# First attention of a gated cross-attention kernel: scores and both mixes made adjacent, fewer pipeline turns, input normalisation on Pool

## The chip, the cores and the metric

The kernel runs on one core of a Trainium2 chip. The metric is the device time of one execution in microseconds (us), lower is better. The engines are TensorE (PE, with its weight loads PEld), VectorE (DVE), ScalarE (ACT), Pool (POOL, GpSimd) and SyncE (SP), each working through its own queue in order and waiting for the others on semaphores. A mean granted TensorE clock of 0.97 of the full 2.4 GHz was recorded in the profiled execution.

## The reference

Two layers, each of a cross-attention and a feed-forward part, act on x of (32, 64, 128), which is 2048 rows or 16 tiles of 128 rows (two sequences of 64 in each). What the change touches is the first attention alone:

```
lat = layernorm(layernorm(x)); ctx = layernorm(ctx)      # affine w, b each
q   = lat @ Wq;  k, v = [ctx; lat] @ Wkv                 # 8 heads of 64
q   = l2norm(q) * q_scale;  k = l2norm(k) * k_scale
p   = softmax(8 * q @ k.T, masked)                       # per sequence, 64 queries, 128 keys
y   = layernorm((p @ v) @ Wo) ;  x = x + tanh(g) * y
```

Behind it follow a mixture of 16 experts with a shared feed-forward part, a second attention with 16 heads of 8, and a feed-forward part with quantised activations. All arithmetic of the first attention is float32.

## The kernel before

`first_half` writes one queue for each engine by hand. The 16 tiles run through a software pipeline: a loop over turns `s` (`TURNS`, 2 to 22), in which each engine's queue calls small functions for tile `s`, `s - 1`, and so on down to `s - 7`. The order of those calls in each queue is the schedule; waits on semaphores are in the functions. Tiles 0 and 1 are started by straight code ahead of the loop.

What happens to a tile `t`, with the engine in brackets:

- `normalise` (VectorE, into `xn`), `xT` (TensorE, transposes into bank `p_x`), `affine` (ScalarE, into `kvT`), `replace_masked` (VectorE).
- `project(0)`, `project(1)`, `project(2)` (TensorE, queries and the keys of both sequences, into banks `p_q`, `p_y`, `p_k`), `square` (ScalarE), `reduce` (VectorE, sums of squares per head), `inverse_norm` (Pool, a power of -1/2 of 128x8), `scale` (VectorE). `project_v` (TensorE, into `p_x`) and `values` (ScalarE) make the values.
- `turn_queries` and `turn_keys` (TensorE, transposes; the keys of sequence b into bank `p_m[b]`), `queries_out` and `keys_out` (ScalarE).
- `scores` (TensorE, 16 matmuls on 64x64 parts of the array, into `p_s`), `row_max` and `shift` (VectorE), `exp` (ScalarE), `probs_T` (TensorE, into `p_m[a]`), `probs_out` (ScalarE), `mix` (TensorE, 8 matmuls for each a on 128x64 parts, into `p_m[a]`).
- `attend` (VectorE, a reciprocal and a multiplication for each a: the division by the softmax sum), `att_T` (TensorE, into `p_k`), `att_out` (ScalarE), `out_proj` (TensorE, into `p_y`).
- `read_output` (VectorE), `out_norm` and `add_bias` (Pool), `write_output` (VectorE, the new rows of `xs`), then `row_stats`, `row_moments` (VectorE), `inverse_root` (Pool) and `next_input` (VectorE) for the norm of the next part.

All eight banks of PSUM are in use and shared between the steps, so that many waits say that a bank has been read. Those on which the steps below rest: `att_T(t)` waits for `scaled` of tile t + 2 (`scale(t + 2, 2)` reads `p_k`), and `probs_T(t, 1)` for `kT_ready` of tile t + 1 (`keys_out(t + 1, 1)` reads `p_m[1]`).

The row sums of the inputs come in three groups of tiles (0 and 1, 2 to 5, 6 to 15): `row_sums` and `group_moments` on VectorE, `inverse_roots` on Pool. The third group's are done at the ends of turns 3 and 4, and its roots in turn 5. VectorE's 32x32 transposes of expert weights stand in turns 8 to 15.

## Time and profile before

| | |
|---|---|
| Median of 3 runs | 406.14 us (405.77 to 408.43) |
| The profiled execution: its time | 406.96 us |
| The profiled execution: span of its trace | 404.5 us |
| PE busy (matmuls) | 371.9 us, 92% |
| PEld busy (weight loads) | 274.4 us, 68% |
| DVE busy | 323.2 us, 80% |
| ACT busy | 258.3 us, 64% |
| POOL busy | 221.4 us, 55% |

In the span's slices of 10 us, PE shows nine tenths or more from the third to the twenty-seventh; the first attention fills the first 190 us, the experts follow to about 265 us, and the second attention and last part fill the rest. A timeline row gives the start in us from the span's start, the length in us, the engine, the line of the kernel, the operation with the tile it writes and those it reads, the shapes and how many operations are merged in the row. Behind it, in brackets, stands the time the engine sat idle before it and what ended that. Since matmuls are pipelined and their ends are modelled, what a block of matmuls costs TensorE is read from its start to the start of the next block. Operations of the other engines overlap by about 0.1 us too.

### The profile page before, as it was taken

How to read it: one execution, taken by the hardware profiler on the slowest of the kernel's cores; microseconds unless marked ns; L12 is line 12 of the kernel's file. 1: busy time of each engine (PE TensorE's matmuls, PEld its weight loads, DVE VectorE, ACT ScalarE, POOL GpSimd, SP SyncE). 2: the span in 40 equal slices, each digit the busy share in tenths (PEclk: the TensorE clock that was granted, in tenths of full speed). 3: DMA queues.
4: the chain of work that ended last, by engine and by line, in shares of the span. 5: the costliest groups of instructions: out<-in, count | busy, mean ns of one | idle time of the engine just before them, and what ended most of it. 6: DMA issues, size and time to landing. Idle time of an engine off the chain costs nothing. (4 is left out here: it accounts for less than half of the span.)

```text
span 404.5 us, 10543 instructions
## 1 busy us (share of the span) xinstructions
PE 371.9 (92%) x3599; PEld 274.4 (68%) x3612; DVE 323.2 (80%) x911; ACT 258.3 (64%) x514; POOL 221.4 (55%) x388
## 2 busy tenths in 40 slices
PE   7799999999999999999999999999799888886675
PEld 7356766676666666678756888787577777765464
DVE  4889999899989989888482888464647888887896
ACT  2578767777777777776654222345357777777784
POOL 4574577766666666663231000076438888877760
PEclk9999999999999999999999999999769999999689
DMA  5979999900000000000000000000000000000003
GB/s 152 258 145 115 138 128 125 93 2 2 2 2 1 2 2 2 2 0 5 0 2 0 2 0 2 1 2 2 0 2 2 2 2 4 2 2 2 2 13 92
DMA packets 61283, 13.27 MB, mean 33 GB/s; under 512 B 51488, under 2 KB 60592, under 8 KB 61232
## 3 DMA queue, kind: packets, MB, share of 16 engines
q1 hardware_dynamic: 59776, 11.94, 21.4%
q10 hardware_dynamic: 1328, 0.66, 0.6%
q8 instruction: 30, 0.49, 0.5%
q14 instruction: 21, 0.17, 0.2%
q0 software_dynamic: 128, 0.00, 0.0%
HBM read 11.55 MB, written 1.05 MB: 31 GB/s over the span
## 5 line engine op out<-in xcount | busy, mean ns | idle before, releaser
L398 POOL TENSOR_TENSOR a_rn<-a_ssq,neghalf 128x8 f32<-128x8 f32 x48 | 79.0, 1655 | 29.1 <-DVE a_ssq L999 24.5
L999 DVE TENSOR_REDUCE a_ssq<-q_home 128x8 f32<-128x512 f32 x48 | 32.3, 673 | 6.5 <-ACT q_home L784 6.4
L90 POOL TENSOR_TENSOR nrow<-mrow 128x2 f32<-128x2 f32 x32 | 6.3, 198 | 55.8 <-DVE mrow L86 55.5
L487 PE MATMUL a_x<-wkv_a,a_kvT 128*128 128x512 f32 x64 | 34.5, 621 | 0.9 <-ACT kv_home L790 0.8
L790 ACT ACTIVATE kv_home<-a_x,maskcol 128x512 f32<-128x512 f32 x32 | 21.9, 684 | 18.4 <-PE a_x L487 18.4
L1346 POOL TENSOR_TENSOR b_k<-b_ksb,quad 128x256 f32<-128x256 f32 x32 | 19.0, 614 | 15.5 <-ACT b_ksb L1697 15.5
L1861 DVE TENSOR_REDUCE b_mx<-b_s 128x16 f32<-128x1024 f32 x16 | 19.6, 1224 | 6.3 <-PE b_s L1504 6.3
L414 POOL TENSOR_TENSOR a_yr<-a_ymv,eps_row 128x1 f32<-128x1 f32 x16 | 3.1, 191 | 37.8 <-DVE a_ymv L1042 37.8
L1018 DVE TENSOR_REDUCE a_mx<-a_s 128x4 f32<-128x512 f32 x32 | 21.9, 685 | 2.0 <-PE a_s L513 1.9
L802 ACT ACTIVATE kv_home<-a_m,cols 128x512 f32<-128x512 f32 x32 | 22.0, 686 | 0.8 <-PE a_m L501 0.6
L532 PE MATMUL a_m<-kv_home,p_home 128*64 128x65 f32 x512 | 22.0, 228 | 0.3 <-ACT p_home L812 0.3
L513 PEld LDWEIGHTS a_s<-kv_home,q_home 64*64 64x64 f32 x512 | 13.9, 132 | 12.1 <-issue 12.1
L1025 DVE TENSOR_TENSOR p_home<-a_s,a_mx 128x512 f32<-128x512 f32 x32 | 21.8, 682 | 0.0
L523 PEld LDWEIGHTS a_m<-ident,p_home 128*128 128x128 f32 x128 | 14.6, 140 | 10.2 <-issue 10.0
L501 PEld LDWEIGHTS a_m<-ident,q_home 128*128 128x128 f32 x128 | 15.3, 140 | 9.2 <-issue 7.9
L532 PEld LDWEIGHTS a_m<-kv_home,p_home 128*64 128x64 f32 x512 | 17.7, 137 | 5.5 <-issue 5.5
L812 ACT COPY p_home<-a_m 128x512 f32<-128x512 f32 x32 | 18.7, 586 | 4.0 <-PE a_m L523 4.0
L551 PEld LDWEIGHTS a_y<-wo_a,p_home 128*128 128x128 f32 x128 | 16.6, 191 | 6.4 <-issue 6.2
L92 POOL TENSOR_TENSOR nrow<-nrow,neghalf 128x1 f32<-128x1 f32 x32 | 18.8, 588 | 2.5
L523 PE MATMUL a_m<-ident,p_home 128*128 128x128 f32 x128 | 20.1, 280 | 0.0
L807 ACT ACTIVATE p_home<-p_home 128x512 f32<-128x512 f32 x32 | 19.9, 622 | 0.3 <-DVE p_home L1025 0.3
L501 PE MATMUL a_m<-ident,q_home 128*128 128x128 f32 x128 | 19.3, 273 | 0.4 <-DVE q_home L1011 0.4
(294 smaller groups left out, 1150.7 us busy)
## 6 DMA issues: line engine op xcount, KB each, us to landing
w_gu<-in_L_ffn_Wg_dram SPq DMA_DIRECT2D x4, 512.0 KB, 9.2
w_gu<-in_L_ffn_Wu_dram SPq DMA_DIRECT2D x4, 512.0 KB, 11.2
w_d<-in_L_ffn_Wd_dram SPq DMA_DIRECT2D x8, 256.0 KB, 8.5
out_dram<-xs SPq DMA_DIRECT2D x8, 128.0 KB, 1.8
xs<-in_x_dram SPq DMA_DIRECT2D x1, 640.0 KB, 11.2
cs<-in_ctx_dram SPq DMA_DIRECT2D x1, 640.0 KB, 11.2
wkv_a<-in_L_xattn_Wkv_dram SPq DMA_DIRECT2D x1, 512.0 KB, 7.5
nat<-in_L_ffn_w_dram SPq DMA_DIRECT2D x2, 256.0 KB, 3.1
```

The source lines that it names most:

```text
L398: nc.gpsimd.tensor_tensor(rn[:, tp, i, :], ssq[:, tp, i, :], neghalf[:, 0:H0], ALU.pow)\
L487: nc.tensor.matmul(p_x[:], kvT[:, tp, b * 2 * S:(b + 1) * 2 * S], wkv_a[:, INNER:2 * INNER], start=True, stop=True).then_inc(vproj_done, 1)
L501: last = nc.tensor.transpose(p_m[b][:, h * P:(h + 1) * P], kn[:, b, h * P:(h + 1) * P], ident[:])
L523: last = nc.tensor.transpose(p_m[a][:, h * P:(h + 1) * P], pr[:, a, h, :], ident[:])
L532: last = nc.tensor.matmul(p_m[a][b * S:(b + 1) * S, h * W:(h + 1) * W], prT[:, a, h, b * S:(b + 1) * S], vaug[:, tp, b, 2 * h + a, :], sta ...
L790: nc.scalar.activation(vaug[:, tp, b, :, 0:DH0], p_x[:].rearrange("p (h d) -> p h d", h=H0), ACT.Copy, scale=maskcol[:, 2 * t + b:2 * t + ...
L802: nc.scalar.activation(kT[:, tp, b, :, :], p_m[b][:].rearrange("p (h k) -> p h k", h=HP), ACT.Copy, scale=cols[:, 4:5]).then_inc(kT_ready, 1)
L807: nc.scalar.activation(pr[:, a], pr[:, a], ACT.Exp).then_inc(exped, 1)
L999: nc.vector.tensor_reduce(ssq[:, tp, i, :], sq[:, i, :].rearrange("p (h d) -> p h d", h=H0), AX.X, ALU.add).then_inc(reduced, 1)
L1018: nc.vector.tensor_reduce(mx[:, a, :], p_s[a][:].rearrange("p (h k) -> p h k", h=HP), AX.X, ALU.max)\
L1025: nc.vector.tensor_tensor(pr[:, a], s3, mx[:, a, :].unsqueeze(2).to_broadcast([P, HP, P]), ALU.subtract).then_inc(shifted, 1)
L1861: nc.vector.tensor_reduce(mx[:, tp], s4, AX.X, ALU.max).then_inc(maxed, 1)
```

## The change

The tiles pass through the same operations with the same operands. What moves:

- **TensorE**: `probs_T(s - 2, 1)`, `xT(s + 1)`, `scores(s - 1)` and both halves of `mix(s - 2)` close a turn. Before, `probs_T(s - 3, 1)` and `mix(s - 3)` opened it, with `xT(s)` and `turn_queries(s - 1)` between them.
- **ScalarE**: `affine(s + 1)` ends a turn; `values(s - 1, 1)` comes ahead of `att_out`, and `exp(s - 2, 1)` and `square(s, 1)` ahead of `keys_out(s - 1, 1)`.
- **VectorE**: `reduce(s)` and `scale(s, 0)` move into the turn of their own tile; both `attend` come ahead of `shift(s - 2, 0)`; `write_output` follows `read_output` in the same turn, and `next_input` one turn after that.
- **Pool** makes `normalise` from tile 2 on, one turn ahead. The moments hold the mean's negative, so that both engines add.
- `TURNS` ends at NT + 4 instead of NT + 6 (turns 2 to 20).

TensorE, one turn before, from the first key projection on (`a_m` are the banks `p_m`, `a_s` those of the scores, `a_q` the queries', `a_x` the inputs' and values'):

```order
L523 MATMUL a_m<-ident,p_home 128x128 x4
L478 MATMUL a_k<-wkv_a,a_kvT 128x512
L513 MATMUL a_s<-kv_home,q_home 64x128 x16
L523 MATMUL a_m<-ident,p_home 128x128 x4
L459 MATMUL a_x<-ident,p_home 128x128
L460 MATMUL a_x<-ident,p_home 128x128
L532 MATMUL a_m<-kv_home,p_home 64x65 x8
L493 MATMUL a_q<-ident,q_home 128x128 x4
L532 MATMUL a_m<-kv_home,p_home 64x65 x8
L487 MATMUL a_x<-wkv_a,a_kvT 128x512
```

The same stretch now, to the next turn's query transposes:

```order
L495 MATMUL a_y<-wkv_a,a_kvT 128x512
L540 MATMUL a_m<-ident,p_home 128x128 x4
L495 MATMUL a_k<-wkv_a,a_kvT 128x512
L540 MATMUL a_m<-ident,p_home 128x128 x4
L476 MATMUL a_x<-ident,p_home 128x128
L477 MATMUL a_x<-ident,p_home 128x128
L530 MATMUL a_s<-kv_home,q_home 64x128 x16
L549 MATMUL a_m<-kv_home,p_home 64x65 x16
L510 MATMUL a_q<-ident,q_home 128x128 x4
```

The second `probs_T` has moved ahead of the scores, and the two mixes follow the scores directly.

ScalarE before, from `keys_out(s - 1, 0)` on:

```order
L802 ACTIVATE kv_home<-a_m,cols 128x512
L817 COPY p_home<-a_k 128x512
L802 ACTIVATE kv_home<-a_m,cols 128x512
L784 ACTIVATE q_home<-a_y 128x512
L807 ACTIVATE p_home<-p_home 128x512
L790 ACTIVATE kv_home<-a_x,maskcol 128x8x64
L812 COPY p_home<-a_m 128x512
L784 ACTIVATE q_home<-a_k 128x512
L812 COPY p_home<-a_m 128x512
```

ScalarE now, from the same operation on:

```order
L818 ACTIVATE kv_home<-a_m,cols 128x512
L806 ACTIVATE kv_home<-a_x,maskcol 128x8x64
L833 COPY p_home<-a_k 128x512
L823 ACTIVATE p_home<-p_home 128x512
L800 ACTIVATE q_home<-a_y 128x512
L818 ACTIVATE kv_home<-a_m,cols 128x512
L828 COPY p_home<-a_m 128x512
L800 ACTIVATE q_home<-a_k 128x512
L828 COPY p_home<-a_m 128x512
```

The second `keys_out` (the later ACTIVATE of `kv_home<-a_m,cols`) now stands behind the exponential and the square of the first key projection.

VectorE before, around the first `row_max` of a turn (`a_ssq` is `reduce`'s result, `a_mx` `row_max`'s, `a_rsum` the reciprocals of `attend`):

```order
L999 TENSOR_REDUCE a_ssq<-q_home 128x8
L1058 SCALAR_TENSOR_TENSOR xs<-p_home,a_yr 128x128
L1011 SCALAR_TENSOR_TENSOR q_home<-a_rn,a_q 128x512
L1018 TENSOR_REDUCE a_mx<-a_s 128x4
L999 TENSOR_REDUCE a_ssq<-q_home 128x8
L1011 SCALAR_TENSOR_TENSOR q_home<-a_rn,a_y 128x512
L1025 TENSOR_TENSOR p_home<-a_s,a_mx 128x512
L1031 RECIPROCAL a_rsum<-a_m 128x4
L1034 TENSOR_TENSOR p_home<-a_m,a_rsum 128x4x64
L1031 RECIPROCAL a_rsum<-a_m 128x4
L1034 TENSOR_TENSOR p_home<-a_m,a_rsum 128x4x64
L993 COPY_PREDICATED a_kvT<-masked,a_kvT 128x2x64
```

VectorE now, from the first `row_max` to `scale(s - 1, 2)`:

```order
L1034 TENSOR_REDUCE a_mx<-a_s 128x4
L1027 SCALAR_TENSOR_TENSOR q_home<-a_rn,a_y 128x512
L1034 TENSOR_REDUCE a_mx<-a_s 128x4
L1047 RECIPROCAL a_rsum<-a_m 128x4
L1050 TENSOR_TENSOR p_home<-a_m,a_rsum 128x4x64
L1047 RECIPROCAL a_rsum<-a_m 128x4
L1050 TENSOR_TENSOR p_home<-a_m,a_rsum 128x4x64
L1041 TENSOR_TENSOR p_home<-a_s,a_mx 128x512
L1057 BN_STATS a_yst<-a_y 128x6
L1058 BN_AGGR a_ymv<-a_yst 128x2
L1060 SCALAR_TENSOR_TENSOR p_home<-a_y,a_ymv,rows 128x128
L1027 SCALAR_TENSOR_TENSOR q_home<-a_rn,a_k 128x512
```

Both `row_max`, both `attend`, one `shift` and `read_output` now stand between the scores and the last `scale`.

The diff, without blank lines:

```diff
--- before.py
+++ after.py
@@ -369,7 +369,7 @@
-        TURNS = range(2, NT + 7)
+        TURNS = range(2, NT + 5)
         @block.gpsimd
         def _(pool):
@@ -415,24 +415,41 @@
                 pool.wait_ge(y_rstd, 2 * t + 1)
                 nc.gpsimd.tensor_tensor(yr[:, tp, :], yr[:, tp, :], neghalf[:, 0:1], ALU.pow).then_inc(y_rstd, 1)
+            def normalise(t, tp):
+                wait(pool, xT_done, t - 1 if t > 2 else t)
+                nc.gpsimd.tensor_scalar(xn[:, tp, 0, :], cs[:, t, :], moments[:, 0, t, 0:1], moments[:, 0, t, 1:2],
+                                        ALU.add, ALU.mult)
+                nc.gpsimd.tensor_scalar(xn[:, tp, 1, :], xs[:, t, :], moments[:, 1, t, 0:1], moments[:, 1, t, 1:2],
+                                        ALU.add, ALU.mult).then_inc(xn_ready, 1)
+
             inverse_roots(0)
             for i in range(3):
                 inverse_norm(0, 0, i)
             inverse_roots(1)
+            pool.wait_ge(norms_ready, 2)
+            normalise(2, 0)
+            inverse_norm(1, 1, 0)
+            inverse_norm(1, 1, 1)
             for s in TURNS:
+                if exists(s - 1, NT):
+                    inverse_norm(s - 1, (s - 1) % 2, 2)
+                if s == 5:
+                    inverse_roots(2)
+                    pool.wait_ge(norms_ready, 3)
+                if exists(s + 1, NT):
+                    normalise(s + 1, (s + 1) % 2)
+                if exists(s - 2, NT):
+                    weigh(s - 2, s % 2)
                 if exists(s - 4, NT):
                     add_bias(s - 4, s % 2)
-                if exists(s - 1, NT):
-                    for i in range(3):
-                        inverse_norm(s - 1, (s - 1) % 2, i)
-                if exists(s - 2, NT):
-                    weigh(s - 2, s % 2)
-                if s == 5:
-                    inverse_roots(2)
-                if exists(s - 6, NT):
-                    inverse_root(pool, s - 6).then_inc(root_ready, 1)
                 if exists(s - 4, NT):
                     out_norm(s - 4, s % 2)
+                if exists(s, NT):
+                    inverse_norm(s, s % 2, 0)
+                if exists(s - 5, NT):
+                    inverse_root(pool, s - 5).then_inc(root_ready, 1)
+                if exists(s, NT):
+                    inverse_norm(s, s % 2, 1)
                 if s == 10:
                     pool.wait_ge(late_in, LATE)
                     pool.wait_ge(gate_done, 1)
@@ -647,19 +664,11 @@
             project(1, 1, 1)
             turn_keys(0, 1)
             project(1, 1, 2)
+            xT(2, 0)
             scores(0, 0)
             for s in TURNS:
-                if exists(s - 3, NT):
-                    probs_T(s - 3, 1)
-                if exists(s, NT):
-                    xT(s, s % 2)
-                if exists(s - 3, NT):
-                    mix(s - 3, (s - 3) % 2, 0)
                 if exists(s - 1, NT):
                     turn_queries(s - 1, (s - 1) % 2)
-                if exists(s - 3, NT):
-                    mix(s - 3, (s - 3) % 2, 1)
-                if exists(s - 1, NT):
                     project_v(s - 1, (s - 1) % 2, 0)
                 if exists(s - 4, NT):
                     out_proj(s - 4)
@@ -678,8 +687,15 @@
                     probs_T(s - 2, 0)
                 if exists(s, NT):
                     project(s, s % 2, 2)
+                if exists(s - 2, NT):
+                    probs_T(s - 2, 1)
+                if exists(s + 1, NT):
+                    xT(s + 1, (s + 1) % 2)
                 if exists(s - 1, NT):
                     scores(s - 1, (s - 1) % 2)
+                if exists(s - 2, NT):
+                    mix(s - 2, s % 2, 0)
+                    mix(s - 2, s % 2, 1)
                 if s == NT + 1:
                     pe.wait_ge(late_in, LATE)
                     pe.wait_ge(qT_ready, NT)
@@ -848,36 +864,36 @@
             square(1, 1, 1)
             keys_out(0, 0, 1)
             square(1, 1, 2)
+            affine(2, 0)
             for s in TURNS:
-                if exists(s, NT):
-                    affine(s, s % 2)
-                if s == 2:
-                    open_gates()
                 if exists(s - 1, NT):
                     queries_out(s - 1, (s - 1) % 2)
                     values(s - 1, (s - 1) % 2, 0)
                 if exists(s - 2, NT):
                     exp(s - 2, 0)
+                if s == 2:
+                    open_gates()
                 if exists(s, NT):
                     square(s, s % 2, 0)
                 if exists(s - 1, NT):
                     keys_out(s - 1, (s - 1) % 2, 0)
+                    values(s - 1, (s - 1) % 2, 1)
                 if exists(s - 3, NT):
                     att_out(s - 3)
+                if exists(s - 2, NT):
+                    exp(s - 2, 1)
+                if exists(s, NT):
+                    square(s, s % 2, 1)
                 if exists(s - 1, NT):
                     keys_out(s - 1, (s - 1) % 2, 1)
-                if exists(s, NT):
-                    square(s, s % 2, 1)
-                if exists(s - 2, NT):
-                    exp(s - 2, 1)
-                if exists(s - 1, NT):
-                    values(s - 1, (s - 1) % 2, 1)
                 if exists(s - 2, NT):
                     probs_out(s - 2, 0)
                 if exists(s, NT):
                     square(s, s % 2, 2)
                 if exists(s - 2, NT):
                     probs_out(s - 2, 1)
+                if exists(s + 1, NT):
+                    affine(s + 1, (s + 1) % 2)
                 if s == NT + 1:
                     act.wait_ge(weights_turned, 1)
                     nc.scalar.copy(ws_t[:, 0:4, :].rearrange("p i k -> p (i k)"), p_q[:]).then_inc(weights_out, 1)
@@ -940,7 +956,7 @@
                 nc.vector.tensor_tensor(m_sum, stats[:, :, r, 1], stats[:, :, r, 4], ALU.add)
                 nc.vector.tensor_tensor(var, stats[:, :, r, 2], stats[:, :, r, 5], ALU.add)
                 moment(nc.vector.tensor_tensor(m_dif, stats[:, :, r, 1], stats[:, :, r, 4], ALU.subtract))
-                nc.vector.tensor_scalar(moments[:, :, r, 0], m_sum, 0.5, None, ALU.mult)
+                nc.vector.tensor_scalar(moments[:, :, r, 0], m_sum, -0.5, None, ALU.mult)
                 moment(nc.vector.scalar_tensor_tensor(m_dif, m_dif, 0.25, m_dif, ALU.mult, ALU.mult))
                 moment(nc.vector.scalar_tensor_tensor(var, var, 1.0 / D, m_dif, ALU.mult, ALU.add))
@@ -980,9 +996,9 @@
             def normalise(t, tp):
                 wait(dve, xT_done, t - 1)
                 nc.vector.tensor_scalar(xn[:, tp, 0, :], cs[:, t, :], moments[:, 0, t, 0:1], moments[:, 0, t, 1:2],
-                                        ALU.subtract, ALU.mult)
+                                        ALU.add, ALU.mult)
                 nc.vector.tensor_scalar(xn[:, tp, 1, :], xs[:, t, :], moments[:, 1, t, 0:1], moments[:, 1, t, 1:2],
-                                        ALU.subtract, ALU.mult).then_inc(xn_ready, 1)
+                                        ALU.add, ALU.mult).then_inc(xn_ready, 1)
             def replace_masked(t, tp):
@@ -1118,46 +1134,48 @@
             group_moments(1, last)
             scale(0, 0, 2)
             later = sum(GROUPS[2]) // 2
+            reduce(1, 1, 0)
+            reduce(1, 1, 1)
+            scale(1, 1, 0)
+            reduce(1, 1, 2)
             for s in TURNS:
-                if exists(s - 1, NT):
-                    reduce(s - 1, (s - 1) % 2, 0)
-                if exists(s, NT):
-                    for i, (first, _) in enumerate(GROUPS):
-                        if s == first:
-                            dve.wait_ge(norms_ready, i + 1)
-                    normalise(s, s % 2)
-                if exists(s - 1, NT):
-                    reduce(s - 1, (s - 1) % 2, 1)
-                if exists(s - 5, NT):
-                    write_output(s - 5, (s - 5) % 2)
-                if exists(s - 1, NT):
-                    scale(s - 1, (s - 1) % 2, 0)
                 if exists(s - 2, NT):
                     row_max(s - 2, 0)
                 if exists(s - 1, NT):
-                    reduce(s - 1, (s - 1) % 2, 2)
                     scale(s - 1, (s - 1) % 2, 1)
                 if exists(s - 2, NT):
-                    shift(s - 2, 0)
+                    row_max(s - 2, 1)
                 if exists(s - 3, NT):
                     attend(s - 3, 0)
                     attend(s - 3, 1)
+                if exists(s - 2, NT):
+                    shift(s - 2, 0)
+                if exists(s - 4, NT):
+                    read_output(s - 4, s % 2)
+                if exists(s - 1, NT):
+                    scale(s - 1, (s - 1) % 2, 2)
                 if exists(s, NT):
                     replace_masked(s, s % 2)
-                if exists(s - 2, NT):
-                    row_max(s - 2, 1)
-                if exists(s - 1, NT):
-                    scale(s - 1, (s - 1) % 2, 2)
-                if exists(s - 7, NT):
-                    next_input(s - 7)
+                    reduce(s, s % 2, 0)
                 if exists(s - 2, NT):
                     shift(s - 2, 1)
                 if exists(s - 5, NT):
                     row_stats(dve, s - 5, (s - 5) % 2, x_new)
+                    row_moments(dve, s - 5, (s - 5) % 2)
+                if s == NT + 4:
+                    product(0)
+                if NT - 8 <= s < NT:
+                    dve.wait_ge(w_in, 16 * 16)
+                    turn_expert(nc, weights, (s - (NT - 8)) // 2, (s % 2,))
+                if exists(s, NT):
+                    scale(s, s % 2, 0)
+                    reduce(s, s % 2, 1)
                 if exists(s - 4, NT):
-                    read_output(s - 4, s % 2)
+                    write_output(s - 4, s % 2)
                 if exists(s - 5, NT):
-                    row_moments(dve, s - 5, (s - 5) % 2)
+                    next_input(s - 5)
+                if exists(s, NT):
+                    reduce(s, s % 2, 2)
                 if s == 2:
                     gate_rows()
                 if s == 3:
@@ -1181,11 +1199,6 @@
                                                        apply_absolute_value=True)
                     last.then_inc(wsum_ready, 1)
-                if NT - 8 <= s < NT:
-                    dve.wait_ge(w_in, 16 * 16)
-                    turn_expert(nc, weights, (s - (NT - 8)) // 2, (s % 2,))
-                if s == NT + 5:
-                    product(0)
             step = Steps(dve, soft, 1)
             dve.wait_ge(logits_done, 1)
             lg = p_m1[:, 0:NT * E].rearrange("p (t e) -> p t e", e=E)
```

## Rows read from the trace of the kernel before

**Rows 1.** Timeline of TensorE (PE), one turn: start us, length us, engine, line, operation.
```profile
100.72 1.05 PE L551 MATMUL a_y<-wo_a,p_home 128*128 128x128 f32 x8
101.61 1.02 PE L478 MATMUL a_q<-wq_a,a_kvT 128*128 128x512 f32 x2
...
103.77 0.60 PE L542 MATMUL a_k<-ident,p_home 128*128 128x128 f32 x4
...
104.64 1.02 PE L478 MATMUL a_y<-wkv_a,a_kvT 128*128 128x512 f32 x2
...
105.94 1.02 PE L478 MATMUL a_k<-wkv_a,a_kvT 128*128 128x512 f32 x2
106.89 1.10 PE L513 MATMUL a_s<-kv_home,q_home 64*64 64x128 f32 x32
107.93 0.66 PE L523 MATMUL a_m<-ident,p_home 128*128 128x128 f32 x4
...
108.73 0.69 PE L532 MATMUL a_m<-kv_home,p_home 128*64 128x65 f32 x16
109.35 0.66 PE L493 MATMUL a_q<-ident,q_home 128*128 128x128 f32 x4
109.93 0.69 PE L532 MATMUL a_m<-kv_home,p_home 128*64 128x65 f32 x16
110.55 0.70 PE L487 MATMUL a_x<-wkv_a,a_kvT 128*128 128x512 f32 x1
```

**Rows 2.** Timeline of VectorE (DVE) in the same turn.
```profile
103.21 0.28 DVE L1041 BATCH_NORM_STATS2 a_yst<-a_y 128x6 f32<-128x128 f32 x1
...
104.01 0.17 DVE L86 BATCH_NORM_AGGREGATE mrow<-a_nst 128x2 f32<-128x6 f32 x1
...
105.31 0.34 DVE L984 TENSOR_SCALAR p_home<-xs,moments 128x128 f32<-128x128 f32 x1
...
108.06 0.69 DVE L1018 TENSOR_REDUCE a_mx<-a_s 128x4 f32<-128x512 f32 x1 [0.19 <-PE a_s L513]
108.67 0.67 DVE L999 TENSOR_REDUCE a_ssq<-q_home 128x8 f32<-128x512 f32 x1
...
110.46 0.17 DVE L1031 RECIPROCAL a_rsum<-a_m 128x4 f32<-128x4 f32 x1
...
111.01 0.17 DVE L1031 RECIPROCAL a_rsum<-a_m 128x4 f32<-128x4 f32 x1
```

**Rows 3.** Timeline of ScalarE (ACT) in the same turn.
```profile
104.89 0.69 ACT L802 ACTIVATE kv_home<-a_m,cols 128x512 f32<-128x512 f32 x1
105.70 0.60 ACT L784 ACTIVATE q_home<-a_y 128x512 f32<-128x512 f32 x1
106.19 0.62 ACT L807 ACTIVATE p_home<-p_home 128x512 f32<-128x512 f32 x1
```

**Rows 4.** Timeline of Pool: an inverse norm, and two tensor_scalar of 128x128.
```profile
105.22 1.68 POOL L398 TENSOR_TENSOR a_rn<-a_ssq,neghalf 128x8 f32<-128x8 f32 x1 [0.18 <-DVE a_ssq L999]
...
115.39 1.21 POOL L440 TENSOR_SCALAR rows<-rows,gates 128x128 f32<-128x128 f32 x2
```

**Rows 5.** Timelines of Pool, TensorE and VectorE, turns 1 to 6.
```profile
21.47 3.27 POOL L398 TENSOR_TENSOR a_rn<-a_ssq,neghalf 128x8 f32<-128x8 f32 x2 [0.39 <-DVE a_ssq L999]
...
34.09 1.12 PE L487 MATMUL a_x<-wkv_a,a_kvT 128*128 128x512 f32 x2
...
67.38 1.12 PE L487 MATMUL a_x<-wkv_a,a_kvT 128*128 128x512 f32 x2
...
48.39 1.06 DVE L933 BATCH_NORM_STATS2 a_stats<-xs 128x6 f32<-128x128 f32 x5
...
51.60 0.68 DVE L999 TENSOR_REDUCE a_ssq<-q_home 128x8 f32<-128x512 f32 x1
```

**Rows 6.** Timeline of TensorE, the end of the first attention.
```profile
175.20 1.12 PE L487 MATMUL a_x<-wkv_a,a_kvT 128*128 128x512 f32 x2
...
191.67 1.02 PE L596 MATMUL a_s<-xnT_all,ws_t 128*128 128x512 f32 x2
```

## The prediction

> **What bounds the kernel now.** I read the busy table first: TensorE 92%, VectorE 80%, ScalarE 64%, Pool 55%. The slices show TensorE full while the first attention runs, so I went to its timeline, then to the timelines of the engines it waits for. One turn there [rows 1] has no gap. The value projections of tiles 4 and 14 start at 67.38 and 175.20 [rows 5, 6]: ten turns at 10.78 us. So the turn is TensorE's own work, and a change helps only by shortening that work or hurts by making TensorE wait.
>
> A projection (128x512) takes 0.86 from start to start: 104.64 to 105.94 is a projection and four transposes, 103.77 to 104.64 is eight transposes (0.435 per four) [rows 1]. Where the array's tiling changes, starts lie further apart. The projection ahead of the scores takes 0.95 (0.09 more); the transposes between scores and first mix 0.80 instead of 0.655 (0.145, two changes); the query transposes between the mixes 0.58 instead of 0.435 (0.145, two changes). Five changes cost 0.38, 0.076 each; a turn has six.
>
> **The change, part by part.** I set 0 at the query transposes.
>
> *TensorE's order.* Scores and both mixes adjoin, so three changes are left: into the scores, from scores (64x64) to mixes (128x64), and out. I charge each 0.08, saving 0.24. Whether scores to mixes costs anything no row shows, since they never adjoin before; its bounds are 0 and the 0.145 that a way out plus a way in costs around the query transposes, and I take 0.08, the mean of the five. The Trainium skill, TensorEngine Tiling (Array Packing), Key Properties, says that changing the tiling mode, not merely the tile, drains TensorE; by it that third change is paid too, as in my sum, and taken as free the sum would be about 1 us lower. Places in the new turn: value projection 0.51, att_T 4.43 (3.05 from the output projection, 0.86 before it) [rows 1], second key transposes 4.87, first key projection 5.30, probs_T(0) 6.16, second key projection 6.60, probs_T(1) 7.46, xT 7.90, scores 8.20, mixes 9.32, end 10.54.
>
> *A new wait at probs_T(1).* It needs bank m1, hence keys_out(1), and ScalarE now makes square(1) ahead of keys_out(1). From the first key projection's start, ScalarE's square starts 1.06 later (104.64 to 105.70), the next operation 0.49 after that, keys_out lasts 0.69 [rows 1, 3], and a semaphore costs 0.04 (the projection ends 1.02 after its start, the square starts at 1.06). That is 2.28; TensorE has 0.86 + 0.435 + 0.86 = 2.16 of work. It waits 0.12, and restarting costs like a change (0.05 to 0.08): 0.18. Turn: 10.54 + 0.18 = 10.72, a gain of 0.06 only. Bounds: 0.24 if ScalarE is in time, a loss of 0.1 if it is later by its semaphore and an exponential.
>
> *VectorE's order.* It no longer normalises (two of 0.34, one in [rows 2]) and has less work than TensorE's turn, but from the scores on its chain is dense: row_max(0) starts 1.17 after the scores (106.89 to 108.06), then three 512-wide operations at 0.60, two attends at 0.55, shift(0) at 0.60, read_output 0.80, and scale(2), 0.68 long [rows 2]: 1.17 + 4.98 + 0.04 = 6.19. att_T waits for that scale since it writes bank k. TensorE gets there after 1.12 + 1.22 + 0.51 + 3.92 = 6.77. Room: 0.58. Ahead of row_max(0) VectorE idles some 0.38 (square(2) starts at 7.92 behind keys_out and a copy, reduce(2) 8.57 to 9.17; scores end for it at 9.55). In all 0.96. In steady turns this hides everything, the weight transposes too, which stand behind this chain.
>
> It does not hide the statistics of the third group. Ten bn_stats at a turn's end take 2.0 (two rows of five, 1.06 each), with the moments 3.2 (48.39 to 51.60) [rows 5]. They now stand directly ahead of the dense chain. The following turns lose 2.0 - 0.96 = 1.0 and 3.2 - 0.96 = 2.25. Turns 3 to 5 take 3 x 10.72 - 0.89 (no output projection in turn 3) + 3.25 = 34.5, against 33.29 before (34.09 to 67.38): **+1.2**. The two weight sums of turn 7 (1.2) cost 0.25 more. The third group's inverse roots on Pool fall behind the wait, and I cost them at nothing; without that cover they delay scale(0) and cost some 0.5.
>
> *Pool normalising.* A tensor_scalar of 128x128 takes 0.61 there [rows 4], so 1.2 per turn for the 0.5 taken from VectorE. Pool has room: 5.0 of inverse norms, 1.2, and about 2.5 of small work in 10.7, and xT needs the result six microseconds later. At the start it has no room: the two stand between the second group's roots and tile 1's inverse norms, which began at 21.47 [rows 5]. Roots end near 21.1, so the norms begin near 22.4, 0.9 later, and so do query scale and query transposes. Then probs_T(1) of tile 0 waits 0.5 for shift, exponential and keys. Against 0.4 of saved changes: **+1.0** at turn 3.
>
> *Turns 6 to 15.* Ten times -0.06, plus 0.25: **-0.35**.
>
> *The end.* One turn less depth shortens VectorE's part, yet TensorE still has scores, mix, att_T and output projection of tile 15 in series, and its fillers (weight and row transposes) stand behind that mix instead of between. From value projection (15) at 0: VectorE reaches scale(2) at 3.43, att_T 3.5, att_out 4.1, exp(1) 4.6, keys_out(1) 5.1, probs_T(1) 5.85, scores 6.4. From the scores at 0: row_max twice, attend twice, att_T 3.6, shift(0), exp, probs_T(0) 4.85, read_output, shift(1), exp, probs_T(1) 6.25, mixes 6.8 to 8.3, fillers to 9.3, output projection to 10.2, att_T and fillers to 11.5, last output projection, shared gate at 12.4. Together 18.8; before, 175.20 to 191.67 is 16.47 [rows 6]: **+2.3**. Bounds 0 and 3.5. Behind the gate nothing is moved but one product.
>
> **Sum:** 1.0 + 1.2 - 0.35 + 2.3 = 4.15. On the profiled execution (404.5 span, 406.96 time) 411.1; that execution lies 0.8 above the median of 406.14, so against the median **410.3**.
>
> **Rivals.**
> 1. *TensorE alone decides.* If ScalarE frees m1 within 2.16 and VectorE's late chain meets no waiting TensorE, 13 turns give 0.24 each (3.1), the 1.8 lost before in turns 3 to 5 (33.29 against 3 x 10.78 - 0.89) goes, the last turns save 0.5, the start still costs 1.0: -4.4, **401.7**. For it: TensorE is full in every steady turn, ScalarE has a third of its time free. Against: 2.28 against 2.16. Chance 0.22; decided at keys_out(1).
> 2. *Steady turns as forecast, ends covered.* VectorE's backlog costs half, the end 0.5: **407**. Chance 0.12.
> 3. *VectorE and Pool block each other.* In the new order write_output and next_input, with inputs in SBUF, run at 7.7 to 8.2 beside Pool's third inverse norm (1.68 long). If they waited for its end, reduce(2) would come 1.3 later, over the 0.96 by 0.35 to 0.4 per turn: about +5 on the forecast, **415**. In the trace a normalising tensor_scalar began at 105.31 inside the inverse norm of 105.22 to 106.90 and took its usual 0.34 [rows 2, 4], so I give it 0.08. The Trainium skill, SBUF — State Buffer, "SBUF: two separate sides", has this as a rule: the port pair that VectorE and GpSimd share is locked for a whole instruction and the other blocks; this row does not agree.
>
> My forecast has 0.58.
>
> **How the numbers follow.** The forecast's own spread is 407.5 to 413 (change of tiling 0 to 0.145: 2 us; the end 0 to 3.5). About 1% (4.1 us) is what a measurement can tell here: under 402.1 is faster, over 410.2 slower. Faster is rival 1 in some six of ten cases, 0.13. Slower is a little over half of the forecast and rival 3, 0.40. The rest, 0.47, lies within 1%. The range reaches from rival 1 to the forecast's upper end and leaves out rival 3 and the rest of rival 1: 402 to 413.5.
>
> **What would show it.** Turn length 10.7 (10.5 says rival 1, 11.1 rival 3); TensorE waiting for ScalarE ahead of probs_T(1) in each turn; waits of about 1 and 2.2 ahead of att_T in turns 4 and 5, ended by VectorE's scale; value projection (4) about 2.2 later than 67.38; scores (15) to shared gate 12.4 with waits at both probs_T. I am wrong if ScalarE is ready early or the end is filled.

## The result, and the profile of the changed kernel

The changed kernel takes 408.71 us (median of 20 runs, 405.02 to 410.06) against 405.51 us of the kernel before on the same chips (20 runs, 402.62 to 408.43): ratio 1.009, 95% interval 1.007 to 1.011. It is 3.2 us slower; the forecast was 4.15 us slower. The clock does not explain it: the mean granted TensorE clock is 0.979 over these 20 runs, and 0.979 over the 23 runs of the kernel before that were taken beside the last kernels below. The profiled execution took 409.31 us, its span is 406.6.

The page of the changed kernel, span and busy table (busy us, share of the span, instructions):

```profile
span 406.6 us, 10556 instructions
...
PE 368.5 (91%) x3612; PEld 269.5 (66%) x3612; DVE 319.4 (79%) x883; ACT 256.9 (63%) x514; POOL 233.4 (57%) x416
```

TensorE has 3.4 us less work than before (371.9) and 2.1 us more span. So it waits more, and the question is where. The start of the first value projection of a tile (`project_v(t, 0)`) is a mark that both traces have; between two marks nothing behind or ahead of them interferes.

| stretch, us | before | changed | difference | forecast |
|---|---|---|---|---|
| first masked projection to mark 2 | 21.33 | 22.44 | +1.11 | +1.0 |
| mark 2 to mark 5 (turns 3 to 5) | 33.29 | 34.97 | +1.68 | +1.2 |
| mark 5 to mark 15 (turns 6 to 15) | 107.82 | 105.34 | -2.48 | -0.35 |
| mark 15 to the shared gate | 16.47 | 19.09 | +2.62 | +2.3 |
| sum | | | +2.93 | +4.15 |

The first masked projection itself (12.76 before, 13.59 now) waits for a load; over the twelve kernels below it starts between 12.4 and 13.8, in no relation to the edits, so it is left out of the sum.

TensorE, one turn of the changed kernel, which answers to [rows 1]:

```profile
109.10 1.02 PE L495 MATMUL a_k<-wkv_a,a_kvT 128*128 128x512 f32 x2
110.14 0.63 PE L540 MATMUL a_m<-ident,p_home 128*128 128x128 f32 x4
...
110.91 1.10 PE L530 MATMUL a_s<-kv_home,q_home 64*64 64x128 f32 x32
111.95 1.15 PE L549 MATMUL a_m<-kv_home,p_home 128*64 128x65 f32 x32
113.03 0.66 PE L510 MATMUL a_q<-ident,q_home 128*128 128x128 f32 x4
113.53 1.02 PE L504 MATMUL a_x<-wkv_a,a_kvT 128*128 128x512 f32 x2
114.39 1.05 PE L568 MATMUL a_y<-wo_a,p_home 128*128 128x128 f32 x8
```

The scores (110.91) follow those before them (100.41, in the turn with the weight sums) by 10.50, and 10.50 or 10.51 is the turn from here on, against 10.79. Scores to mixes takes 1.04, both mixes 1.08 (before: 0.62 and 0.62, with the transposes between, [rows 1]). The key projection ahead of `probs_T(1)` takes 1.04 instead of 0.86: that is the new wait of 0.18.

ScalarE in that turn [rows 3], the queue that `probs_T(1)` waits for:

```profile
108.86 0.60 ACT L800 ACTIVATE q_home<-a_y 128x512 f32<-128x512 f32 x1
109.36 0.68 ACT L818 ACTIVATE kv_home<-a_m,cols 128x512 f32<-128x512 f32 x1
```

The square (L800) starts ahead of `keys_out(1)` (L818), which ends at 110.04 where TensorE was ready for `probs_T(1)` at 109.10 + 0.86 = 109.96, and starts at 110.14.

VectorE [rows 2] and Pool [rows 4], the end of the same turn:

```profile
110.31 0.34 DVE L1074 SCALAR_TENSOR_TENSOR xs<-p_home,a_yr 128x128 f32<-128x128 f32 x1
110.57 0.34 DVE L1066 TENSOR_SCALAR x_norm<-xs,nrow 128x128 f32<-128x128 f32 x1
...
103.49 0.45 POOL L420 TENSOR_SCALAR p_home<-cs,moments 128x128 f32<-128x128 f32 x1
...
110.47 3.28 POOL L398 TENSOR_TENSOR a_rn<-a_ssq,neghalf 128x8 f32<-128x8 f32 x2 [0.59 <-DVE a_ssq L1015]
```

Pool's normalising takes 0.45 for each of its two operations. `write_output` and `next_input` (L1074, L1066) run from 110.31 to 110.91, Pool's next inverse norms from 110.47 on, and both keep their 0.34; `next_input` lies wholly inside the first of those norms.

TensorE in turns 4 and 5, and VectorE between them [rows 5]; brackets show the idle time ahead of a row and what ended it:

```profile
47.51 1.13 PE L568 MATMUL a_y<-wo_a,p_home 128*128 128x128 f32 x8 [0.45 <-DVE q_home L1027]
...
60.66 1.13 PE L568 MATMUL a_y<-wo_a,p_home 128*128 128x128 f32 x8 [1.85 <-DVE q_home L1027]
...
59.05 0.17 DVE L964 TENSOR_SCALAR moments<-a_tmp 128x10 f32<-128x10 f32 x1
...
59.72 0.68 DVE L1027 SCALAR_TENSOR_TENSOR q_home<-a_rn,a_y 128x512 f32<-128x512 f32 x1
```

The moments of tiles 6 to 15 end (59.05) directly ahead of `row_max` and `scale(1)` (L1027 at 59.72), and the output projection at 60.66 waited 1.85 for that `scale`, whose bank it writes.

TensorE at the end of the first attention [rows 6]:

```profile
176.34 1.02 PE L504 MATMUL a_x<-wkv_a,a_kvT 128*128 128x512 f32 x2
...
182.44 0.63 PE L540 MATMUL a_m<-ident,p_home 128*128 128x128 f32 x4 [0.95 <-ACT p_home L823]
183.00 1.10 PE L530 MATMUL a_s<-kv_home,q_home 64*64 64x128 f32 x32
...
187.87 0.66 PE L540 MATMUL a_m<-ident,p_home 128*128 128x128 f32 x4 [0.60 <-ACT p_home L823]
189.28 0.66 PE L540 MATMUL a_m<-ident,p_home 128*128 128x128 f32 x4 [0.75 <-ACT p_home L823]
...
195.43 1.02 PE L613 MATMUL a_s<-xnT_all,ws_t 128*128 128x512 f32 x2
```

Scores of tile 15 start 6.66 behind the mark, the shared gate 12.43 behind the scores, with 0.95, 0.60 and 0.75 of waiting for exponentials (L823) at three `probs_T`.

Behind the gate the two traces differ by something that is not the change. Windows of 200 to 210 and 280 to 300 us (busy time of PE, PEld, DVE, ACT, POOL, then the granted TensorE clock, DMA share and GB/s), first of before, then of the changed kernel:

```profile
200.00:210.00 10.00, 9.85 (x68) 4.96 (x68) 8.91 (x31) 5.71 (x12) 2.15 (x2) 1.00 0.01 2
280.00:300.00 20.00, 16.90 (x152) 12.97 (x151) 10.39 (x25) 8.95 (x21) 9.13 (x21) 0.69 0.01 2
```

```profile
200.00:210.00 10.00, 10.00 (x39) 6.54 (x39) 3.02 (x9) 4.13 (x7) 0.00 (x0) 0.66 0.00 0
280.00:300.00 20.00, 16.74 (x184) 12.94 (x183) 11.85 (x34) 10.88 (x28) 12.54 (x30) 1.00 0.00 1
```

The columns behind the busy times are the ones that count: 0.66 and 0.69 mean that TensorE had 1.2 GHz for part of the window and 2.4 for the rest, the changed kernel right behind the gate, the kernel before in the second attention. From the gate to the second attention's first transposes the profiled runs take either 68.7 us (before and five others) or 72.1 (the changed kernel and seven others), so a fall there costs 3.4 us, whatever the edit. Single spans scatter by 2 us or more, and the experiments are therefore read between marks. Behind the gate the kernel before takes 212.8 us to the end of its span and the changed one 211.2, which is why the spans differ by 2.1 us and the gates by 3.8.

### The profile page after: what moved, and what is told of

Read it like the earlier page. It is cut to its first block and busy times, and to the rows that moved or that the text cites. A ratio compares the mean times of both kernels' runs of the same rounds, so it can differ in the third digit from the quotient of the medians.

```text
span 406.6 us, 10556 instructions
## 1 busy us (share of the span) xinstructions
PE 368.5 (91%) x3612; PEld 269.5 (66%) x3612; DVE 319.4 (79%) x883; ACT 256.9 (63%) x514; POOL 233.4 (57%) x416
## 5 line engine op out<-in xcount | busy, mean ns | idle before, releaser
L398 POOL TENSOR_TENSOR a_rn<-a_ssq,neghalf 128x8 f32<-128x8 f32 x48 | 78.6, 1650 | 32.9 <-DVE a_ssq L1015 32.9
L504 PE MATMUL a_x<-wkv_a,a_kvT 128*128 128x512 f32 x64 | 32.9, 595 | 0.8 <-ACT kv_home L806 0.8
L823 ACT ACTIVATE p_home<-p_home 128x512 f32<-128x512 f32 x32 | 20.3, 635 | 15.3 <-DVE p_home L1041 15.1
L812 ACT COPY q_home<-a_q 128x512 f32<-128x512 f32 x16 | 9.4, 585 | 23.5 <-PE a_q L510 23.5
L818 ACT ACTIVATE kv_home<-a_m,cols 128x512 f32<-128x512 f32 x32 | 21.8, 683 | 0.3 <-PE a_m L518 0.3
L1879 DVE TENSOR_TENSOR b_pr<-b_s,b_mx 128x1024 f32<-128x1024 f32 x16 | 19.5, 1216 | 0.2
L568 PE MATMUL a_y<-wo_a,p_home 128*128 128x128 f32 x128 | 17.2, 277 | 2.3 <-DVE q_home L1027 2.3
L843 ACT ACTIVATE wkv_a<-a_s 128x512 f32<-128x512 f32 x14 | 8.4, 598 | 17.1 <-PE a_s L630 15.1
```

The source lines that it names most:

```text
L398: nc.gpsimd.tensor_tensor(rn[:, tp, i, :], ssq[:, tp, i, :], neghalf[:, 0:H0], ALU.pow)\
L504: nc.tensor.matmul(p_x[:], kvT[:, tp, b * 2 * S:(b + 1) * 2 * S], wkv_a[:, INNER:2 * INNER], start=True, stop=True).then_inc(vproj_done, 1)
L568: last = nc.tensor.matmul(p_y[:, 0:D], attT[:, h, :], wo_a[:, h, :], start=(h == 0), stop=(h == HP - 1))
L818: nc.scalar.activation(kT[:, tp, b, :, :], p_m[b][:].rearrange("p (h k) -> p h k", h=HP), ACT.Copy, scale=cols[:, 4:5]).then_inc(kT_ready, 1)
L823: nc.scalar.activation(pr[:, a], pr[:, a], ACT.Exp).then_inc(exped, 1)
```

## The experiments

### Each step of the forecast taken back alone

ScalarE copies the second keys ahead of the second square:

```diff
-                if exists(s, NT):
-                    square(s, s % 2, 1)
                 if exists(s - 1, NT):
                     keys_out(s - 1, (s - 1) % 2, 1)
+                if exists(s, NT):
+                    square(s, s % 2, 1)
```

> The changed kernel with one edit: ScalarE makes keys_out(s - 1, 1) ahead of square(s, 1). Theory A (TensorE waits at probs_T(1) for keys_out behind the square): the projection ahead of probs_T(1), 1.04 us from start to start now, falls to 0.86, a turn from 10.51 to 10.33, and turns 6 to 15 from 105.3 to about 103.5; in all some 2.5 us less up to the shared gate. Theory B (the 0.18 is the way TensorE goes from a projection to transposes there, or the square passes its own lateness on through the sums of squares): the turn stays at 10.45 to 10.51.

TensorE of that kernel, the second key projection and `probs_T(1)`:

```profile
119.22 1.02 PE L495 MATMUL a_k<-wkv_a,a_kvT 128*128 128x512 f32 x2
120.08 0.60 PE L540 MATMUL a_m<-ident,p_home 128*128 128x128 f32 x4
```

The key projection takes 0.86 again, the turn 10.30, turns 6 to 15 take 103.64: 1.70 less, theory A. The wait at `probs_T(1)` in turn 2 also fell from 0.95 to 0.46, and the start got 0.50 shorter. In all it is only 1.0 us less up to the gate and not the 2.5 expected, since turns 3 to 5 took 35.96, 0.99 more, and the end 19.28, 0.19 more. In turns 3 to 5 the granted clock was 0.50 from 61 to 63 us, right behind a wait of 1.93 ahead of the output projection; the output projection and the query projection behind it took 1.38 and 1.71 instead of 0.97 and 0.86. Turn 5, which holds them, took 0.92 more. The time of the one run was 407.57 us. The wait of 0.18 per turn is shown to be ScalarE's order, and it is the only gap in the steady turn.

The statistics of tiles 6 to 15 stand behind `read_output` and the moments of the output, where VectorE waits, instead of at the turn's end:

```diff
+                if s == 3:
+                    dve.wait_ge(third_in, 16 * 2)
+                    row_sums(GROUPS[2][0], later)
+                if s == 4:
+                    group_moments(2, row_sums(later, GROUPS[2][1]))
                 if s == NT + 4:
                     product(0)
...
-                if s == 3:
-                    dve.wait_ge(third_in, 16 * 2)
-                    row_sums(GROUPS[2][0], later)
-                if s == 4:
-                    group_moments(2, row_sums(later, GROUPS[2][1]))
```

> The changed kernel with one edit: the row sums and moments of the third group stand ahead of scale(s, 0) in turns 3 and 4 instead of at the turn's end. Theory A (VectorE's chain from the scores to its last scale has only about 1 us of room, so what stands directly ahead of it is paid by TensorE): the wait of turn 4 (0.45 + 0.36) goes, that of turn 5 (1.85 + 0.25) falls to 0.5 to 1.1; turns 3 to 5, 34.97 us now, take 33.0 to 33.7. Theory B (the waits come from Pool's inverse roots of the third group, 3.5 us long, or from the sums' mere amount on VectorE): turns 3 to 5 stay at 34.5 to 35.5.

Turns 3 to 5 fell to 32.57, more than expected, but turn 6 grew from 10.50 to 12.50: together 45.07 against 45.47 (406.12 us). Pool and VectorE show what is late next:

```profile
58.87 3.53 POOL L392 TENSOR_TENSOR moments<-moments,neghalf 128x20 f32<-128x20 f32 x1
...
64.71 1.64 POOL L398 TENSOR_TENSOR a_rn<-a_ssq,neghalf 128x8 f32<-128x8 f32 x1
...
66.38 0.69 DVE L1027 SCALAR_TENSOR_TENSOR q_home<-a_rn,a_q 128x512 f32<-128x512 f32 x1 [2.85 <-POOL a_rn L398]
```

Pool's power over the 20 variances (L392, 3.53 long) stands ahead of the next norms (L398 at 64.71), and VectorE's query scale waited 2.85 for them. In the changed kernel VectorE waits 0.74 for those norms, as in every later turn, so there the power was covered by VectorE's own delay, as the forecast had it. Two kernels ask how much of the rest is Pool's. In one the statistics are a turn earlier still and the power is in turn 4 (shown):

```diff
+                if s == 4:
+                    inverse_roots(2)
                 if exists(s - 5, NT):
                     inverse_root(pool, s - 5).then_inc(root_ready, 1)
```

> The statistics of tiles 6 to 15 go to VectorE's idle place late in turns 2 and 3, and Pool's power of 3.54 us on them to its idle place in turn 4 (it waits 3.36 us there in the run with the statistics moved alone). In that run turns 3 to 5 fell from 34.97 to 32.57 us, but turn 6 grew from 10.50 to 12.50, since Pool's power stood ahead of the norms of the next tile. Theory A, Pool's power is what turn 5 or 6 waits for: turns 3 to 6 fall from 45.47 to 42.3 to 43.2 us. Theory B, VectorE has no room for the statistics in turns 2 and 3 and delays row_max there: 44.5 to 45.5.

44.89 for turns 3 to 6 (409.66 us): theory B's range. VectorE's sums of squares came later for Pool at the end of turn 2 (Pool idle for 2.08 ahead of the norms at 33.68, for 1.40 in the changed kernel), turn 3 took 10.46 instead of 10.00, and in turn 4 the power stood in the way again:

```profile
59.00 0.69 DVE L1028 SCALAR_TENSOR_TENSOR q_home<-a_rn,a_y 128x512 f32<-128x512 f32 x1 [1.67 <-POOL a_rn L398]
```

In the other kernel, the one with the statistics moved alone, the power is cut to 2 elements in each row, which leaves the inverse deviations of tiles 7 to 15 uncomputed:

```diff
+                if i == 2:
+                    end = first + 1
                 nc.gpsimd.tensor_tensor(moments[:, :, first:end, 1], moments[:, :, first:end, 1],
```

> The changed kernel with the statistics of tiles 6 to 15 moved later in their turns, as in the run with that alone, and Pool's power on them made over 2 elements for each row instead of 20, which leaves the inverse deviations of tiles 7 to 15 uncomputed (the time alone is of interest). Theory A, with the statistics moved, Pool's 3.53 us power in turn 5 is what turn 6 waits for (VectorE's query scale stood 2.85 us idle for Pool's next norms): the power falls to some 0.6 us and turns 3 to 6, 45.07 there and 45.47 in the changed kernel, to 42.3 to 43.2. Theory B, what turns 5 and 6 lose is VectorE's own backlog: 44.5 to 45.1.

Turns 3 to 6 take 43.06, turn 6 alone 10.50 (406.62 us): theory A. Of the 3.5 us that these turns stand above four steady ones (45.47 against 42.0), 2.4 went with the statistics moved and the power cut. VectorE's statistics and Pool's power are two causes, one behind the other: with the statistics moved, the power takes 2.0 of the 2.4 back. No place tried holds both.

The weight transposes at the end are put into the two `probs_T` waits of turn 17:

```diff
+                if s == NT + 1:
+                    pe.wait_ge(late_in, LATE)
+                    pe.wait_ge(qT_ready, NT)
+                    for i in range(4):
+                        last = nc.tensor.transpose(p_q[:, i * P:(i + 1) * P], nat[:, i, :], ident[:])
+                    last.then_inc(weights_turned, 1)
                 if exists(s - 2, NT):
                     probs_T(s - 2, 0)
+                if s == NT + 1:
+                    pe.wait_ge(v_ready, 2 * NT)
+                    turn_rows(0, QT, p_x)
...
-                if s == NT + 1:
...
-                    turn_rows(0, QT, p_x)
```

> The changed kernel with one edit: in the turn after the last tile's scores the weight transposes and the first row transposes stand ahead of and behind probs_T(15, 0) instead of behind the last mix. Theory A (the end is a chain through VectorE, ScalarE and TensorE, during which TensorE has nothing to do since its fillers stand behind the mix): from value projection (15) to the shared gate 19.09 us now, 18.1 to 18.4 then, the whole 0.93 of fillers falling into the waits of 0.60 and 0.75. Theory B (the fillers are hidden anyway, or delay the chain by as much as they fill): 18.9 to 19.2.

18.27 instead of 19.09, theory A; the waits at the two `probs_T` fell from 0.60 and 0.75 to 0.17 and 0.31 (410.21 us for the run; its first 20 us ran at a mean clock of 0.91).

VectorE normalises tile 2, which Pool did ahead of tile 1's norms:

```diff
             inverse_roots(1)
-            pool.wait_ge(norms_ready, 2)
-            normalise(2, 0)
             inverse_norm(1, 1, 0)
...
             reduce(1, 1, 0)
+            dve.wait_ge(norms_ready, 2)
+            normalise(2, 0)
             reduce(1, 1, 1)
```

> The changed kernel with one edit: VectorE normalises tile 2, as before, between two sums of tile 1, and Pool goes from the second group's roots straight to tile 1's inverse norms. Theory A (at the start the normalisation holds up Pool's inverse norms): the wait of 0.85 ahead of the query transposes of tile 1 falls to 0.1 to 0.4, and from the mask's arrival (the first masked projection) to value projection (2), 22.44 us now, it takes 21.4 to 21.8. Theory B (Pool's order does not matter there, as the start waits for the mask and for the chain of the first tile): 22.2 to 22.5.

The wait at tile 1's query transposes fell from 0.85 to 0.47 and the stretch to mark 2 from 22.44 to 21.90: a tenth of a microsecond short of theory A on both. Pool's normalising is half of what the start lost, `keys_out`'s place the other half. The run took 409.76 us. Its granted clock was 0.91 from 176 to 196 and 0.76 from 196 to 210, and with it the end up to the gate took 20.24 instead of 19.09.

### What a change of tiling costs

> The query transposes go back between the two mixes, so that TensorE goes four times per turn from whole-array tiles to small tiles or back instead of twice; everything else stays. Theory A, every such passage costs the same (the turn before 10.78 us with six of them; now 10.51 with two and a new wait of 0.18, so 0.45 for four, 0.11 each): the turn grows by 0.22 to 10.73 us, turns 6 to 15 from 105.34 to 107.5, the execution by 2.5 to 3 us. Theory B, what was saved is something else (the shorter chain, the place of the projection): the turn stays at 10.5 and 105.3.

```diff
+                if s == 2:
+                    turn_queries(1, 1)
                 if exists(s - 1, NT):
-                    turn_queries(s - 1, (s - 1) % 2)
                     project_v(s - 1, (s - 1) % 2, 0)
...
                 if exists(s - 2, NT):
                     mix(s - 2, s % 2, 0)
+                if exists(s, NT):
+                    turn_queries(s, s % 2)
+                if exists(s - 2, NT):
                     mix(s - 2, s % 2, 1)
```

```profile
112.64 0.69 PE L549 MATMUL a_m<-kv_home,p_home 128*64 128x65 f32 x16
113.25 0.66 PE L510 MATMUL a_q<-ident,q_home 128*128 128x128 f32 x4
113.84 0.69 PE L549 MATMUL a_m<-kv_home,p_home 128*64 128x65 f32 x16
114.45 1.12 PE L504 MATMUL a_x<-wkv_a,a_kvT 128*128 128x512 f32 x2
115.42 1.05 PE L568 MATMUL a_y<-wo_a,p_home 128*128 128x128 f32 x8
```

The turn is 10.85, 0.35 longer, for two passages more: each mix takes 0.61 instead of half of 1.08, the transposes between 0.59 instead of 0.50, the value projection behind the mix 0.97 instead of 0.86. Turns 6 to 15 take 108.44, the run 412.16 us. Theory A is right in kind; a passage costs 0.17 here, not 0.11. That 0.11 had shared 0.45 among four passages.

> The transposes of the inputs go between the scores and the mixes, so that the 64x64 tiles of the scores and the 128x64 tiles of the mixes no longer follow each other; two passages between small and whole tiles are added per turn. Theory A, only passages between whole and small tiles cost and the one from scores to mixes is free (the two pieces took 1.03 and 1.08 us one behind the other): +0.22, the turn 10.73, turns 6 to 15 at 107.5. Theory B, the passage from 64x64 to 128x64 tiles costs as much as any: only one is added, +0.11, turn 10.62, 106.4. If the transposes can follow the last scores with no gap, because their weights are loaded meanwhile: no change.

```diff
-                if exists(s + 1, NT):
-                    xT(s + 1, (s + 1) % 2)
                 if exists(s - 1, NT):
                     scores(s - 1, (s - 1) % 2)
+                if exists(s + 1, NT):
+                    xT(s + 1, (s + 1) % 2)
```

```profile
110.93 1.10 PE L530 MATMUL a_s<-kv_home,q_home 64*64 64x128 f32 x32
111.97 0.33 PE L476 MATMUL a_x<-ident,p_home 128*128 128x128 f32 x1
112.13 0.27 PE L477 MATMUL a_x<-ident,p_home 128*128 128x128 f32 x1
112.34 1.15 PE L549 MATMUL a_m<-kv_home,p_home 128*64 128x65 f32 x32
113.42 0.66 PE L510 MATMUL a_q<-ident,q_home 128*128 128x128 f32 x4
```

The turn is 10.65, 0.15 longer, turns 6 to 15 take 106.52 (410.3 us). With the 0.17 of the split for each passage, a free passage from scores to mixes would have made it 0.34 longer and a paid one 0.17: this is theory B. The scores take 1.04 and the mixes 1.08 either way, which looks as if nothing were paid between them. The single matmuls say otherwise. In the next rows, each from a window narrowed until another matmul comes first, the scores start in groups of four and the mixes in pairs. First the changed kernel:

```profile
111.62 0.40 PE L530 MATMUL a_s<-kv_home,q_home 64*64 64x128 f32 x8
111.73 0.29 PE L530 MATMUL a_s<-kv_home,q_home 64*64 64x128 f32 x4
...
112.06 0.40 PE L549 MATMUL a_m<-kv_home,p_home 128*64 128x65 f32 x8
112.11 0.40 PE L549 MATMUL a_m<-kv_home,p_home 128*64 128x65 f32 x8
```

From the last group but one to the last it is 0.11 (111.62 to 111.73), from the last group to the first mix 0.22 (to 111.95), from the first pair of mixes to the second 0.11 (to 112.06), and some 0.055 from there on. So the last group of scores takes 0.11 more than the groups before it, and the first pair of mixes 0.05 more than the pairs behind it: the direct passage costs 0.16. Now the kernel with the transposes between:

```profile
111.75 0.29 PE L530 MATMUL a_s<-kv_home,q_home 64*64 64x128 f32 x4
...
112.44 0.41 PE L549 MATMUL a_m<-kv_home,p_home 128*64 128x65 f32 x8
```

The last group of scores again takes 0.22 to the next piece (111.75 to 111.97), the first transpose 0.16 instead of 0.11, the second 0.20 (112.13 to 112.34, both rounded), and the first pair of mixes 0.11: two passages, 0.17 and 0.14. One passage of 0.16 is replaced by two of 0.31 together, which is the 0.15. The scores' 1.04 and the mixes' 1.08 hold a part of a passage's price in every kernel here.

Read in the same way, the six passages of a turn before cost 0.14 into the scores, 0.17 out of them, 0.14 into each mix, 0.16 from the first mix to the transposes and 0.20 from the second to the value projection, 0.95 in sum. The three of the changed kernel (into the scores, scores to mixes, mixes to transposes) cost 0.46. The difference is 0.49, which is 10.79 less the 10.30 of the turn without the wait.

> The kernel before, with the second mix moved ahead of the query transposes, so that both mixes stand together: two passages fewer, and nothing else of the change. Theory A, 0.11 each: the turn falls from 10.79 to 10.57 us, turns 6 to 15 from 107.8 to 105.7, the execution to about 403.5 us. Theory B, the passages cost nothing and the gain of the changed kernel is due to its other order: 10.79 and 107.8 stay. The query transposes then start 0.6 us later, which the copy behind them has time for.

```diff
-                if exists(s - 1, NT):
-                    turn_queries(s - 1, (s - 1) % 2)
                 if exists(s - 3, NT):
                     mix(s - 3, (s - 3) % 2, 1)
                 if exists(s - 1, NT):
+                    turn_queries(s - 1, (s - 1) % 2)
                     project_v(s - 1, (s - 1) % 2, 0)
```

```profile
109.03 1.30 PE L532 MATMUL a_m<-kv_home,p_home 128*64 128x65 f32 x32
110.27 0.66 PE L493 MATMUL a_q<-ident,q_home 128*128 128x128 f32 x4
...
108.92 0.59 ACT L811 COPY p_home<-a_m 128x512 f32<-128x512 f32 x1 [0.25 <-PE a_m L523]
```

10.60, turns 6 to 15 at 106.84 (402.5 us against one run of before at 401.71). The mixes take 1.24, not 1.08. The extra time stands where the second mix begins: its first matmul starts at 109.65, 0.15 behind the last of the first mix and not 0.05. ScalarE's copy of the probabilities (L811), for which the second mix waits, ends at 109.51. That the copy is the cause is an inference here; the next kernel, where the copy is over before the mixes start, has 1.09. With the 0.16 added back the two passages are worth 0.35, as in the split.

### Versions that try to beat both

The kernel before, with the query transposes ahead of both mixes, where they cover that copy:

> The kernel before with one line of the program moved: the query transposes go ahead of both mixes instead of between them. Two passages between whole and small tiles fall away per turn, as in the run with both mixes ahead of the transposes, where 0.35 us were saved and 0.16 given back to the second mix's wait for ScalarE's copy of the probabilities; here the transposes (0.5 us) cover that copy. Theory A: the turn falls from 10.79 to 10.44 us, turns 6 to 15 from 107.8 to 104.4, the execution by 3.4 to 4 us, ratio 0.990. Theory B, VectorE, busy 9.9 of 10.79 us, is the bound below 10.6: 10.6 and 106, ratio 0.995.

```profile
107.59 0.27 PE L460 MATMUL a_x<-ident,p_home 128*128 128x128 f32 x1
107.70 0.60 PE L493 MATMUL a_q<-ident,q_home 128*128 128x128 f32 x4
108.23 1.15 PE L532 MATMUL a_m<-kv_home,p_home 128*64 128x65 f32 x32
109.32 1.12 PE L487 MATMUL a_x<-wkv_a,a_kvT 128*128 128x512 f32 x2
```

402.24 us (median of 12) against 404.45, ratio 0.995, interval 0.992 to 0.998. The turn is 10.50, 0.29 less, where the two passages that fell away (first mix to transposes and back) had cost 0.16 and 0.14. But turns 6 to 15 take 106.05 and not ten times 10.5: the turn with the weight sums takes 11.03 and a later one 11.20, which in the kernel before took 10.80 and 10.90. The total is theory B's. In those two turns the time stands ahead of the query transposes (0.24 and 0.41 behind the last input transpose instead of 0.11) and ahead of the first key projection (0.71 behind the second key transposes instead of 0.44), and both wait for VectorE. VectorE was busy for 98.8 of 107.8 us in these ten turns before, so it had 0.9 us to spare in a turn, and has less in one of 10.5.

The kernel before, with only TensorE's pieces brought into the changed kernel's order:

> The kernel before, with its own depth, ScalarE, VectorE and Pool order, and only TensorE's pieces moved: second probabilities, inputs, scores, both mixes, query transposes. Two passages per turn as in the changed kernel, without its other moves. Theory A, four passages at 0.12 saved and nothing given back: the turn 10.32, turns 6 to 15 at 103.2, the execution 4.5 to 5.5 us less than before, ratio 0.987. Theory B, the second probabilities, 1.04 us earlier, wait for ScalarE's exponentials (they end at 106.81, TensorE would be there at 106.89) and row_max comes 0.75 later on VectorE: 10.4 to 10.6, ratio 0.990 to 0.996.

```profile
113.38 0.69 DVE L1016 TENSOR_REDUCE a_mx<-a_s 128x4 f32<-128x512 f32 x1 [1.11 <-PE a_s L513]
...
120.35 1.10 PE L478 MATMUL a_y<-wkv_a,a_kvT 128*128 128x512 f32 x2 [0.59 <-DVE p_home L1042]
```

414.28 us (median of 6), ratio 1.023, interval 1.018 to 1.027: both theories missed. The turn is 11.46. `row_max` waits 1.11 for the scores, everything behind it on VectorE's queue is late, and the key projection waits 0.59 for `read_output`, which frees its bank (L1042 of the row's bracket). This TensorE order alone is a loss. That VectorE's new order is what makes it bearable in the changed kernel is likely from these waits, but no run changes VectorE's order alone.

The changed kernel with four of the edits above: `keys_out`, the statistics a turn earlier with the power in turn 4, the weight transposes, and tile 2 on VectorE:

> The changed kernel with four repairs together: ScalarE's copy of the second keys ahead of the second square (alone 1.7 us less in turns 6 to 15), the statistics of tiles 6 to 15 and Pool's power on them in other places (alone 0.58 less in turns 3 to 6), the first transposes of the weights spread over the last turns (0.82 less behind turn 15), and tile 2 normalised on VectorE (0.54 less before turn 3). Theory A, the four places are independent: 3.6 us less than the changed kernel, about 405.1 us, within 0.3% of the kernel before. Theory B, a wait that one repair takes away comes back behind the next: 406 to 408.

402.93 us (median of 12) against 404.45, ratio 0.997, interval 0.995 to 0.999. Between the marks it is 21.42, 45.04 (turns 3 to 6), 93.22 (7 to 15) and 18.46, in sum 3.70 less than the changed kernel, 3.6 expected: theory A. Stretch by stretch the repairs add up only if all that the first one did is counted: 1.02 less at the start (0.54 and 0.50 alone), 1.62 in turns 7 to 15 (1.61 alone), 0.63 at the end (0.82 less 0.19), 0.43 in turns 3 to 6 (0.58 alone). The expected 3.6 left out the 0.50 and the 0.19, so its nearness is in part luck. The median itself lies 2.2 us under the expected 405.1, and the kernel before beside it is 1.1 us lower than in the first result; the rest is not explained. It is faster than the kernel before, and by the marks than the changed one. The one move on the kernel before has a median 0.2% lower still, which the two intervals do not tell apart.

## Why the prediction was right or wrong

- **What bounds the kernel.** Right. The steady turn is TensorE's own work plus one wait.
- **TensorE's order.** Right in mechanism and in the count, the term mis-sized. The forecast put the scores at 1.12 and both mixes at 1.22; they took 1.04 and 1.08. The step that failed is "I charge each 0.08, saving 0.24": three passages fell away, as it said, but they had cost 0.14 to 0.20 each, and the saving was 0.49 (10.79 - 10.30, the turn without the wait). The 0.08 was read from what the projection and the transposes next to small tiles took beyond their usual time. The other half of each passage's price stands in the last and first matmuls of the scores and mixes, which that reading took for their own length. Against the forecast this is 0.23 per turn, over ten turns 2.3 us. The Trainium skill, TensorEngine Tiling (Array Packing), Key Properties, has it that a change of tiling mode drains TensorE. This case's trace agrees for every pair of modes in it: the passage from 64x64 to 128x64 costs 0.16, as much as those to and from whole-array work.
- **A new wait at `probs_T(1)`.** Right: 0.18 forecast, 0.18 measured, and gone with ScalarE's order.
- **VectorE's order.** The backlog of the statistics was right in cause (+1.68 for +1.2). It was larger than that shows: turns 3 to 5 took 4.36 more than three steady ones without the output projection of turn 3, where the forecast had 3.25, and the shorter turn hid 0.66 of it. The waits were expected ahead of `att_T`; most of them (0.45 and 1.85) stand ahead of the output projection, which waits for `scale(1)` as `att_T` does for `scale(2)`. The weight sums cost 0.50, not 0.25. That Pool's power costs nothing in the changed kernel was right; the kernel with the statistics moved shows it is 2 us behind that cover.
- **Pool normalising.** 0.45 each instead of the 0.61 taken from another tensor_scalar; without effect. The start: +1.11 for +1.0. Counted from the first masked projection, Pool's inverse norms began 0.56 and the query transposes 0.54 later instead of 0.9 (their wait grew by 0.62), and the wait for the keys was 0.95 instead of 0.5, so the two errors offset each other.
- **The end.** 19.09 for 18.8, scores to gate 12.43 for 12.4, with the waits named. Nothing behind the gate changed: the run with the weight transposes moved takes 68.74 from the gate to the second attention's first transposes, as does the kernel before.
- **The sum.** By the marks it was 1.2 us too high. Turns 6 to 15 were put 2.1 too high, and the start, the statistics and the end 0.9 too low together, so part of the nearness is luck. Two readings by name were off by one tile: the value projections at 67.38 and 175.20 are those of tiles 5 and 15, not 4 and 14. The first of them came 3.62 later than 67.38, not 2.2, with 0.83 of that the later load.
- **The rivals.** TensorE alone (401.7) fell at ScalarE's queue, at the ends and at VectorE's statistics, although its turn of 10.5 was met, by chance: 10.50 with a wait in it that this rival did not have. Ends covered (407) fell. VectorE and Pool blocking each other (415) fell: `next_input` (110.57) ran inside Pool's inverse norms and kept its 0.34, and Pool's norms their 1.64. The Trainium skill, SBUF — State Buffer, "SBUF: two separate sides", has that lock as a rule; these rows, like those of the kernel before, do not agree with it.

## What to carry to other kernels

Price a change of the array's tiling on both sides, from single matmuls: half of it stands inside the blocks in small tiles, and a block that never occurs without a passage at its end hides it. A passage between two small tilings counts like any other: bringing scores and mixes together saved one of two passages (0.15), bringing the two mixes together both (0.30 to 0.34). When pieces are brought together, ask first what they now wait for: here one extra element in ScalarE's queue took back more than a third of the gain, the end of the shortened pipeline took 2.6 us longer (0.8 of it for transposes that could have stood in its waits), and the same TensorE order on the old VectorE order lost 2%. Before rewriting all queues, try the smallest move that has the same effect: one line on the kernel before did better than the whole change.

## What the runs showed of the hardware

Each change of the tiling, in float32 at the full clock, cost 0.14 us from whole-array work into 64x64 or 128x64 tiles, 0.16 from 64x64 to 128x64, 0.16 to 0.17 from tiles to transposes, and 0.20 from tiles to a 512-wide projection. It was paid in the last step of the old tiling and the first of the new. Eight of the fourteen profiled executions had TensorE at 1.2 GHz for some microseconds around or right behind the shared gate, at 3.4 us each, and edits that did not touch that code moved it in and out: TensorE had been busy 20.78 us of 176 to 200 in the changed kernel, which had the fall, and 20.77 with the statistics moved, which had not. Falls stood elsewhere too: a mean clock of 0.50 from 61 to 63 us with the second keys copied earlier, and 0.52 from 14 to 16 in the kernel with the weight transposes moved. What decides it stays open.
